# A pairwise-interaction kernel: chunks of 256 samples in place of 512, four left features a unit

**Profile.** One profiled execution on the slowest core, in us unless ns is written; L12 is line 12 of the kernel. 1 busy time (PEld: TensorE's weight loads), 2 busy tenths in 40 slices (PEclk: granted clock), 3 DMA queues, 4 the chain that ended last, 5 costly groups with the idle time before them and its releaser, 6 DMA issues.

```text
span 881.9 us, 14588 instructions
## 1 busy us (share of the span) xinstructions
PE 822.4 (93%) x4160; PEld 294.0 (33%) x4160; DVE 630.6 (72%) x612; ACT 556.4 (63%) x4209; POOL 484.0 (55%) x518
## 2 busy tenths in 40 slices
PE   0268999999999999999999999999999999999977
PEld 0122333333333333333333333333333333333322
DVE  0136889998864579889864579889984469889820
ACT  0000089999910579898921389898931279989941
POOL 6777777777776307777757316777757325500000
PEclk9968999999999999999999999999999999999999
DMA  2134325111111001111101000111101000000000
GB/s 79 51 121 123 82 68 138 28 28 28 29 27 26 12 1 28 28 27 28 27 20 26 10 7 22 29 28 26 29 19 25 12 11 18 20 1 1 1 1 0
DMA packets 22528, 28.37 MB, mean 32 GB/s; under 512 B 10784, under 2 KB 11568, under 8 KB 22448
## 3 DMA queue, kind: packets, MB, share of 16 engines
q0 software_dynamic: 16384, 16.81, 8.4%
q1 hardware_dynamic: 6032, 10.62, 3.9%
q10 hardware_dynamic: 32, 0.01, 0.0%
HBM read 27.40 MB, written 0.01 MB: 31 GB/s over the span
## 4 chain that ended last, share of the span: by engine, by line
PE 73%; ACT 15%; POOL 6%; issue 4%; DVE 2%; DMA 0%; DVEq 0%; POOLq 0%
PE ps_t L387 31%; PE ps_z L416 17%; ACT cross_product L563 13%; PE ps_t L403 10%; PE ps_x L429 8%; POOL octet L319 3%; PE ps_x L438 3%; PE ps_x L347 3%; POOL x_rows L319 2%; DVE product L499 1%; ACT x_sb L544 1%; DVE product L503 1%; ACT h_sb L568 0%; PE ps_x L362 0%; DMA x_rows<-tbl,ids_sb 0%
## 5 line engine op out<-in xcount | busy, mean ns | idle before, releaser
L503 DVE TENSOR_TENSOR product<-ps_t,x_sb 128x1024 f32<-128x1024 f32 x352 | 417.4, 1217 | 132.6 <-PE ps_t L387 132.6
L563 ACT ACTIVATE cross_product<-cross_product 128x64 f32<-128x64 f32 x2048 | 490.0, 244 | 9.1 <-DVE cross_product L515 5.2
L319 POOL DMA_INDIRECT x_rows<-tbl,ids_sb x384 | 362.3, 944 | 238.1 <-DVE extra_sb L485 121.2
L387 PE MATMUL ps_t<-x_sb,k_sb 64*128 64x512 f32 x1536 | 394.0, 622 | 0.7
L563 ACT ACTIVATION_READ_ACCUMULATOR cross_product<-cross_product 128x1 f32 x2048 | 389.0, 190 | 0.0
L387 PEld LDWEIGHTS ps_t<-x_sb,k_sb 64*128 64x128 f32 x1536 | 135.3, 188 | 200.5 <-issue 92.4
L416 PE MATMUL ps_z<-product,selector 128*32 128x512 f32 x1536 | 186.3, 603 | 1.9 <-DVE product L499 1.9
L515 DVE TENSOR_TENSOR cross_product<-ps_t,octet 128x1024 f32<-128x1024 f32 x128 | 155.8, 1217 | 30.6 <-PE ps_t L403 30.6
L319 POOL DMA_INDIRECT octet<-tbl,ids_sb x128 | 121.0, 945 | 42.0 <-issue 38.6
L403 PE MATMUL ps_t<-kc_sb,x_sb 64*128 64x512 f32 x512 | 137.4, 613 | 0.0
L544 ACT COPY x_sb<-ps_x 128x512 f32<-128x512 f32 x64 | 37.3, 582 | 134.6 <-PE ps_x L347 134.6
(11 more groups left out here) (24 smaller groups left out, 83.1 us busy)
## 6 DMA issues: line engine op xcount, KB each, us to landing
k_sb<-kg SPq DMA_DIRECT2D x12, 512.0 KB, 3.8
x_rows<-tbl,ids_sb POOLq DMA_INDIRECT x384, 2.4
octet<-tbl,ids_sb POOLq DMA_INDIRECT x128, 2.4
kc_sb<-kc SPq DMA_DIRECT2D x4, 512.0 KB, 5.1
w_sb<-w SPq DMA_DIRECT2D x1, 1280.0 KB
w_sb<-w SPq DMA_DIRECT2D x1, 512.0 KB
y<-y_sb ACTq DMA_DIRECT2D x16, 0.5 KB
ids_sb<-ids SPq DMA_DIRECT2D x1, 192.0 KB, 4.8
```

Of the source, the lines that this page charges most:

```text
L319: nc.gpsimd.indirect_dma_start(rows[:, t, at:at + D], None, tables[f], bass.IndirectOffsetOnAxis(ap=ids_sb[:, c, n:n + 1], axis=0),).then_ ...
L387: ins = pe.matmul(ps_t[:, bank + side, :], k_sb[rows, u, :], x_sb[rows, (c * ROWS + left // 2) % XSLOTS, :], start=True, stop=True)
L503: ins = dve.tensor_tensor(product[:, v % PSLOTS, :, :], ps_t[:, bank:bank + 2, :], x_sb[:, at:at + 1, :].to_broadcast([P, 2, CHUNK]), ALU. ...
L563: ins = act.activation(terms, terms, ACT.Copy, accum_out=cross_sb[:, t, at:at + 1])
```

**Old kernel.**

| | before |
|---|---|
| time, median of 3 runs | 882.49 us (882.4 to 882.55) |
| the profiled execution | 883.89 us, span 881.9 us |
| TensorE (PE) matmul busy | 822.4 us (93%), 4160 instructions |
| TensorE weight loads (PEld) | 294.0 us (33%), 4160 instructions |
| VectorE (DVE) busy | 630.6 us (72%) |
| ScalarE (ACT) busy | 556.4 us (63%) |
| GpSimd (POOL) busy | 484.0 us (55%) |
| mean granted TensorE clock | 0.986 |

**Computes.**

```python
e = jnp.stack([tbl_0[ids[:, 0]], ..., tbl_31[ids[:, 31]]], axis=1)      # 2048 x 32 x 64
z = jnp.sum(e, axis=-1)
outer = jnp.einsum('bpd,pde,bpe->bp', e[:, II, :], kernels, e[:, JJ, :])  # 496 pairs
h = jnp.concatenate([z, outer, dense_ctx], axis=1)                       # 544
h = jnp.maximum(h @ W_top1 + b_top1, 0.0)                                # 512
h = jnp.maximum(h @ W_top2 + b_top2, 0.0)                                # 256
y = h @ W_top3
```

**Patch.** A chunk is 256 samples, so there are eight. A unit has four left features (two "parts") and makes four products of 256 samples, where before it had two left features and two products of 512; so each chunk has 48 units where it had 96, and a unit fills the same two banks of `ps_t`. Gathers come in quads: eight gathers bring four features of 256 samples, and one turn and one copy of 512 columns bring them to `x_sb`. The cross units take rows 4, 5 and 10 to 15 (before, 8 to 15); their number over the whole batch, 128, and their shapes stay. A burst still covers four units, and makes 16 matmuls of 256 columns (before, 8 of 512), with three sums a chunk of 256 columns each. The tower, with 512 columns as before, works on two chunks at a time, and its steps take the bursts at which no turn is due. Turns and cross units are placed anew in `ORDER`; in the first chunk the turns stand at the units that `TURN_FIRST` names.

```diff
-CHUNK = 512
+
+CHUNK = 256
 CHUNKS = BATCH // CHUNK
 TILES = CHUNK // P
+STACK = 512
+STACKS = BATCH // STACK
+STILES = STACK // P
 ROWS = FEATURES // 2
-PAIRS = CHUNKS * ROWS
+
+QUADS = ROWS // 2
+ALL_QUADS = CHUNKS * QUADS
+QD = 4 * D
...
+CROSS_ROWS = (4, 5, 10, 11, 12, 13, 14, 15)
+NCROSS = len(CROSS_ROWS)
+CROSS = NCROSS * TILES
...
+def row_units(m):
+    lefts = list(range(OROWS if m in CROSS_ROWS else 0, m))
+    if m % 2:
+        lefts[-1:] = [m, m - 1]
+    return [((m, a), (m, b)) for a, b in zip(lefts[::2], lefts[1::2])]
+
+
+UNITS = [u for m in range(ROWS) for u in row_units(m)]
...
-KBLOCK = 8
+KBLOCK = 4
 KBLOCKS = NU // KBLOCK
-CBLOCKS = (ROWS - CROSS_FROM) // 2
+CBLOCKS = NCROSS // 2
 GSLOTS = 3
 TSLOTS = 3
 PSLOTS = 7
 CSLOTS = 3
-XSLOTS = 18
+XSLOTS = 12
+ZSLOTS = 4
 BURST = 4
 ZGROUPS = 64
-ZFULL = 2 * NU // ZGROUPS
+ZFULL = 4 * NU // ZGROUPS
...
+TURN_AT = {4: 0, 5: 6, 6: 13, 7: 19, 8: 25, 9: 31, 10: 37, 11: 42}
+AHEAD = 4
+
+
+def unit_row(u):
+    return UNITS[u][0][0]
+
+
+def part_lefts(m, a):
     return (2 * (m - 1), 2 * m + 1) if a == m else (2 * a, 2 * a + 1)
 
 
-def unit_rights(u):
-    m, a = UNITS[u]
+def part_rights(m, a):
     return (m - 1, m) if a == m else (m, m)
 
 
-def row_start(m):
-    return next(u for u, (r, _) in enumerate(UNITS) if r >= m)
+def quad_start(q):
+    return next(u for u in range(NU) if unit_row(u) // 2 >= q)
...
+        at, q = divmod(turned, QUADS)
+        if q < AHEAD:
+            at, q = at - 1, q + QUADS
+        return (c, u) >= (at, TURN_AT[q]) and not (c == 0 and turned < QUADS)
+
+    def tower():
+        step, s, *n = towers.pop(0)
+        order.append((step, s, *n))
...
+            if event[0] != "burst":
+                continue
+            if event[1] % (2 * BURSTS) == 2 * BURSTS - 1:
+                towers.extend((step[0], event[1] // (2 * BURSTS), *step[1:]) for step in TOWER)
+            if may_turn(c, u):
                 turn()
+            elif towers:
+                tower()
...
+            if c == 0 and 1 <= turned < QUADS and u >= TURN_FIRST[turned]:
                 turn()
-            if n < CROSS and u >= cross_at(c, n):
-                while turned <= c * ROWS + CROSS_FROM + n // TILES:
+            while n < CROSS and u >= cross_at(c, n):
...
+TURN_FIRST = {q: quad_start(q) - 1 if q < 4 else quad_start(q - 1) + 1 for q in range(2, QUADS)}
...
+        x_sb = sb("x_sb", [P, XSLOTS, 2, CHUNK])
         octet = sb("octet", [P, 2, TILES, OCTET * D])
-        x_rows = sb("x_rows", [P, GSLOTS, TILES, 2 * D])
-        k_sb = sb("k_sb", [P, NU, P])
-        kc_sb = sb("kc_sb", [P, ROWS - CROSS_FROM, OCTET * D])
-        product = sb("product", [P, PSLOTS, 2, CHUNK])
-        cross_product = sb("cross_product", [P, CSLOTS, 2, CHUNK])
+        x_rows = sb("x_rows", [P, GSLOTS, TILES, QD])
...
+        product = sb("product", [P, PSLOTS, 4, CHUNK])
+        cross_product = sb("cross_product", [P, CSLOTS, 2, OCTET * D])
...
+                for f in range(4):
                     for t in range(TILES):
-                        n = f * TILES + t
-                        at = (f % 2) * D
+                        n = (4 * q + f) * STILES + c % 2 * TILES + t
                         nc.gpsimd.indirect_dma_start(
-                            rows[:, t, at:at + D], None, tables[f],
-                            bass.IndirectOffsetOnAxis(ap=ids_sb[:, c, n:n + 1], axis=0),
+                            rows[:, t, f * D:(f + 1) * D], None, tables[4 * q + f],
+                            bass.IndirectOffsetOnAxis(ap=ids_sb[:, c // 2, n:n + 1], axis=0),
                         ).then_inc(landed, 16)
...
+                if u == quad_start(m // 2) or UNITS[u][0][1] == m:
+
+                    pe.wait_ge(aux_emptied, AUX[("turn", c * QUADS + m // 2)] + 1)
                 if c == 0 and u % KBLOCK == 0:
                     pe.wait_ge(k_loaded[u // KBLOCK], 16)
                 bank = 2 * SLOT[("unit", v)]
-                for side, left in enumerate(unit_lefts(u)):
-                    rows = slice(side * D, side * D + D)
-                    ins = pe.matmul(ps_t[:, bank + side, :], k_sb[rows, u, :],
-                                    x_sb[rows, (c * ROWS + left // 2) % XSLOTS, :],
-                                    start=True, stop=True)
+                for h, part in enumerate(UNITS[u]):
+                    for side, left in enumerate(part_lefts(*part)):
+                        rows = slice(side * D, side * D + D)
+                        ins = pe.matmul(ps_t[:, bank + side, h * CHUNK:(h + 1) * CHUNK], k_sb[rows, u, h, :],
+                                        x_row(c, left // 2)[rows, :], start=True, stop=True)
                 ins.then_inc(t_ready, 1)
...
-                for half in range(2):
-                    pair = 2 * (k % ZBURSTS) + half
+                for i in range(BURST):
+                    pair = BURST * (k % ZBURSTS) + i
                     for n in range(4):
-                        v = BURST * k + 2 * half + n // 2
                         ins = pe.matmul(ps_z[32 * n:32 * n + 32, :], selector[:, 30 - 2 * pair:62 - 2 * pair],
-                                        product[:, v % PSLOTS, n % 2, :],
+                                        product[:, (BURST * k + i) % PSLOTS, n, :],
                                         start=(pair == 0), stop=(pair == ZGROUPS // 4 - 1))
                 ins.then_inc(sums_done, 1)
...
+                terms = ps_t[:, bank:bank + 2, :].rearrange("p b (h n) -> p (b h) n", n=CHUNK)
+                slot = (c * QUADS + m // 2) % XSLOTS
+                right = x_sb[:, slot, m % 2:m % 2 + 1, :]
+                if UNITS[u][0][1] == m:
+                    dve.tensor_tensor(product[:, v % PSLOTS, 0:2, :], terms[:, 0:2, :], x_sb[:, slot, :, :], ALU.mult)
+                    ins = dve.tensor_tensor(product[:, v % PSLOTS, 2:4, :], terms[:, 2:4, :],
+                                            right.to_broadcast([P, 2, CHUNK]), ALU.mult)
                 else:
-                    at = (c * ROWS + m) % XSLOTS
-                    ins = dve.tensor_tensor(product[:, v % PSLOTS, :, :], ps_t[:, bank:bank + 2, :],
-                                            x_sb[:, at:at + 1, :].to_broadcast([P, 2, CHUNK]), ALU.mult)
+                    ins = dve.tensor_tensor(product[:, v % PSLOTS, :, :], terms,
+                                            right.to_broadcast([P, 4, CHUNK]), ALU.mult)
                 ins.then_inc(product_ready, 1)
```

More of the change, by code:

```diff
@@ L57, with last_plain, last_cross @@
 LAG = 3
[L58 to L67, removed]
-    m, a = UNITS[u]
+TOWER = [("extra",), ("cross turn",), ("h1", 0), ("h1", 1), ("h1", 2), ("h1", 3), ("h2", 0), ("h2", 1), ("y",)]
+TURN_AT = {4: 0, 5: 6, 6: 13, 7: 19, 8: 25, 9: 31, 10: 37, 11: 42}
[3 more added lines that the diff above has]
+def part_lefts(m, a):
     return (2 * (m - 1), 2 * m + 1) if a == m else (2 * a, 2 * a + 1)
-def unit_rights(u):
-    m, a = UNITS[u]
+def part_rights(m, a):
     return (m - 1, m) if a == m else (m, m)
-def row_start(m):
-    return next(u for u, (r, _) in enumerate(UNITS) if r >= m)
-def cross_at(c, n):
[L83 to L90, removed]
+def quad_start(q):
+    return next(u for u in range(NU) if unit_row(u) // 2 >= q)
+def last_plain(q):
+    return max(u for u in range(NU) for part in UNITS[u]
+               if q in [f // 2 for f in part_rights(*part)] + [f // 4 for f in part_lefts(*part)])
+def last_cross(q):
+    return max((n for n in range(CROSS) if CROSS_ROWS[n // TILES] // 2 == q), default=None)
+def cross_at(c, n):
+    return max(quad_start(CROSS_ROWS[n // TILES] // 2), 3 * n) if c == 0 else 3 * n
 def whole_order():
@@ L98, in whole_order @@
     due = []
+    towers = []
     turned = 0
@@ L106, in turn, with may_turn @@
         turned += 1
-    def may_turn(g, u):
-        if turned >= PAIRS:
-            return False
[L112 to L127, removed]
+    def may_turn(c, u):
+        if turned >= ALL_QUADS:
+            return False
+        at, q = divmod(turned, QUADS)
[5 more added lines that the diff above has]
+        order.append((step, s, *n))
     def settle(c, u):
@@ L140, in whole_order @@
         n = 0
[L141 to L146, removed]
+        for u in range(NU):
+            q = unit_row(u) // 2
+            while turned <= c * QUADS + q:
                 turn()
@@ L152, in whole_order @@
             settle(c, u)
-            if u < 32 and u % 4 == 0 and order[-1][0] == "unit" and may_turn(c, u):
+            if c == 0 and 1 <= turned < QUADS and u >= TURN_FIRST[turned]:
                 turn()
-            if n < CROSS and u >= cross_at(c, n):
-                while turned <= c * ROWS + CROSS_FROM + n // TILES:
+            while n < CROSS and u >= cross_at(c, n):
+                while turned <= c * QUADS + CROSS_ROWS[n // TILES] // 2:
                     turn()
@@ L163, in whole_order @@
                 settle(c, u)
+                if c > 0 or n % 2 == 0:
+                    break
```

(174 more changed lines are left out.)

112 lines of the change are left out of this document (51 added, 61 removed).

**Predicted.** The prediction took TensorE to be busy nearly without a break once settled, losing 55 us at the gather-starved start, with ScalarE later setting the pace: 882.5 - 9 - 4 + 2 = 871 us (rounded down from 871.5), range 856 to 892 us.

**Effect.** The edit saved 1.7% of the run time.

The changed kernel takes 867.87 us (867.0 to 868.67), the kernel before 882.52 us (882.4 to 882.61) beside it: ratio 0.9834, 95% interval 0.9817 to 0.9851, 14.65 us less. The profiled executions have spans of 865.5 us and 881.9 us, 16.4 us apart. The profiled execution of the kernel before took 883.89 us, 1.4 us above that median, so the traces show a larger gap than the times.

What follows compares the result with a forecast made beforehand.

Steps and rivals of the forecast that it cites:

- The start was predicted at -9 us: First 100 us, TensorE waiting for gathers: 55 us lost to idle time and slow clock become 46 us, -9.
- 8.5 us of slow clock: First 100 us: TensorE working at granted clock 0.91, then 0.82, costs some 8.5 us; about 4 us after the change.
- The starving ended at 56 us as forecast (58): Start: TensorE is starved until the fifth quad arrives near 58 us; from there work outruns the gathers.
- short matmuls cost next to nothing: Matmuls of 512 columns become two of 256; half a step, 0.21 us, covers the 0.19 us weight load: nothing charged.
- 31 us as the way to fail: Load not quite hidden: 27 ns for each of 768 + 384 added steps, +31 us, so 902 us; slower 0.23.
- earlier, evener cross sums give -4 us: ScalarE, busy 50.00 of 50 us, sets the pace later; cross sums started earlier and spread evenly give -4, an estimate.
- the diagonal units cost 2 us: VectorE: 32 diagonal units become 64, +4.7 us of its work, perhaps 2 us at the end.
- The terms made -11 us: Whole kernel: 882.5 - 9 (start) - 4 (cross sums) + 2 (diagonal units) = 871 us, rounded down from 871.5.

**Why the prediction was right.**

**The main cause.** The kernel became 14.65 us faster mainly because TensorE is starved less at the start. Eight gathers, which take 10 us, bring four features of 256 samples in place of two features of 512, and the pairs among more features are more work, so that TensorE runs out of work for a shorter time. With the first 512 samples brought by plain transfers in place of gathers (the plain start; the changed kernel also asks for its first cross weights earlier) the kernel before took 841.94 us and the changed one 838.31 us: with the starved start gone, 3.6 us of the 14.65 us were left. So about 11 us of the gain are the start. The traces say the same: at sample 512 the changed kernel is 13.8 us ahead, and only 1.8 us with the plain start in both, so 12.0 us are the start. The last turn that waits for a gather stands at 55.88 us in the changed kernel and at 75.64 us before:

```profile
75.64 1.12 PE L347 MATMUL ps_x<-ident,x_rows 128*128 128x128 f32 x4 [2.75 <-DMA x_rows<-tbl,ids_sb]
```

Up to sample 512 TensorE's idle time falls from 46.6 to 38.7 us (7.9). The slow clock costs less as well: the matmuls up to there take 193.06 us before and 184.80 us with the plain start, whose granted clock is full from 20 us on (8.3 more), and in the changed kernel 187.19 and 183.83 us (3.4 more).

**The start was predicted at -9 us and is about -11 to -12.** The prediction had 46.5 us idle and 8.5 us of slow clock become 42 and about 4. The starving ended at 56 us as forecast (58), with the fifth quad (delivery of four features). The 42 us idle were 3 us too high (38.7), and the slow clock was forecast about right (3.4). That its 8.5 us before come so near the 8.3 us of the runs is in part luck: it multiplied busy time by the granted clock's shortfall in the page's column, and that column reads 1.00 in the first 20 us, where a turn takes 1.08 us in place of 0.66. The clock's part also changes from one execution to another. In the kernel before with only its matmuls split, whose start is the same, TensorE's busy time up to sample 512 was 190.23 us in place of 193.06, and the quarter ended 1.7 us earlier (237.94 against 239.68 us). So 1 to 2 us of the start are not a firm number.

**That short matmuls cost next to nothing: it held.** The prediction took a weight load of 0.19 us to be covered by a matmul step of 0.21 us, and named 31 us as the way to fail. With every matmul of the units and sums split, and nothing else changed, the kernel took 1.0 us more (883.32 against 882.32 us). In the changed kernel the loads run without a gap between pairs:

```profile
421.04 2.46 PEld L414 LDWEIGHTS ps_t<-x_sb,k_sb 64*128 64x128 f32 x24 [0.17 <-issue]
```

24 loads in 2.46 us are twelve pairs, 0.2 us each. The Trainium skill ("TensorE: Matmul & The Clock Gate", section "Step-by-step: what each phase is for") says that the weights of the next tile load while the matmul of this one runs; the trace agrees, since loads of 0.19 us leave the pace at 0.21 us a step.

**That earlier, evener cross sums give -4 us: this term failed.** The prediction took ScalarE, busy 50.00 us of 50 from 150 to 200 us, to set the pace there. The chain that ended last seems to say so too; the kernel before and the changed kernel differ much in it:

```profile
PE 73%; ACT 15%; POOL 6%; issue 4%; DVE 2%; DMA 0%; DVEq 0%; POOLq 0%
```

```profile
PE 92%; POOL 4%; issue 2%; ACT 1%; DMA 1%; DVE 0%; DVEq 0%; POOLq 0%
```

ScalarE goes from 15% of the chain to 1%. Yet with half of ScalarE's cross sums left out the kernel before gained 1.1 us (880.87 us) and the changed kernel 2.7 us (865.21 us), and the gap stayed, at 15.7 us. A full ScalarE ran beside TensorE, which was as full: from 150 to 200 us TensorE was busy for 49.99 us with it and without it. What ScalarE cost the kernel before are single waits: just behind sample 512 a turn waited 1.52 us until ScalarE had emptied the PSUM tile. The changed kernel has one of its own, 1.97 us near 88 us, for cross products whose buffers ScalarE empties. With the halved cross sums both are gone. That the cross sums start earlier is true (from 50 to 100 us ScalarE is busy 32.70 us where it was 2.34), but little of the gain hangs on it.

**That the diagonal units cost 2 us: it did not show.** The diagonal units are those whose products VectorE makes in two halves; there are twice as many of them. The lengths of VectorE's products add up to 476.1 us where they were 472.0 us (4.1 more, 4.7 forecast), but all of VectorE's busy time grew by 1.5 us only. TensorE's idle time behind sample 512 did not grow, it fell from 4.1 to 1.7 us, and the last burst waits 1.66 us for the last diagonal product where it waited 1.94.

**How near the sum came.** The terms made -11 us, and -14.65 were measured. That is luck in part: the start gave 2 to 3 us more than forecast, the 2 us charged for VectorE did not show, the split matmuls cost 1.0 us that was not charged, and the 3.6 us that are left outside the start come near the 4 us forecast for ScalarE without being its doing in the main.

**What stays open.** Some 3.6 us of the gain are not the start. In the traces of the two kernels with the plain start the last bursts end 4.4 us apart (803.77 and 799.35 us): 3.2 us of it are TensorE's idle time (17.14 and 13.95 us) and 1.2 us its busy time. The longest piece is a wait of 1.56 us for ScalarE behind sample 512, which the kernel before alone has; 0.8 us lie before that sample. The change places turns, cross units and tower anew all at once, and no run isolated which of these moves removed the waits.

**What to carry to other kernels.**

When a pipeline is starved by gathers of fixed cost at its start, ask how much work each delivery unlocks: where the work is pairs of what has arrived, fewer samples of more features unlock more, at the same bytes. The price of shorter matmuls is read from the timeline of the weight loads: as long as a load is shorter than the halved step, doubling their number costs almost nothing (1.0 us for 1,152 added steps here). And an engine that is 100% busy and stands in the chain that ended last need not be the limit when another is just as full: halving its work shows it.

**What the runs showed of the hardware.**

Three things were not expected. A matmul of 256 float32 columns with a fresh weight load of 128 columns ran at about 0.21 us a step, with a load of 0.19 us under each, so the margin is 0.02 us. And the granted clock after a starved start differed between kernels that starve alike, from the same gathers at the same times: from 50 to 100 us it was 0.82 before, 0.85 with half the cross sums and 0.93 with the matmuls split, with 42.11, 42.01 and 41.90 us busy. In the view of stretches, the one with the matmuls split:

```profile
50.00:100.00 50.00, 41.90 (x426) 28.90 (x424) 33.12 (x34) 2.93 (x5) 37.80 (x41) 0.93 0.39 114
```

And the clock column is no full account of the first 20 us here: it reads 1.00, while the first turn's four matmuls take 1.08 us before and 1.09 us after, as at a granted clock of 0.50 (1.11 us at 45.85 us) and not as at 1.00 (0.66 us at 55.88 us).
